# Squares of z summed by ScalarE itself, in eight operations, in the attention stage of a graph network

**Trace summary.** The page is one execution under the profiler, slowest core; times in us unless marked ns, Lnnn a source line. Parts: engine busy times, 40 slices in busy tenths (PEclk is TensorE's granted clock), DMA queues, the critical chain, the costliest instruction groups (busy, mean ns, idle before and its releaser), DMA issues. The chain is left out here.

```text
span 3923.8 us, 43184 instructions
## 1 busy us (share of the span) xinstructions
PE 2534.2 (65%) x12369; PEld 1796.5 (46%) x12369; DVE 2714.2 (69%) x5779; ACT 1497.0 (38%) x2672; POOL 2542.6 (65%) x2554
## 2 busy tenths in 40 slices
PE   6888888868887849999958888842222245433232
PEld 3555555544444435555537777732222234322221
DVE  6777655568887457887856877758999968633333
ACT  4555555545555525555534444422222212100000
POOL 4444444445777746666637777767777577677776
PEclk9999988886565567777769999975555555555555
DMA  4545444441222222232214444446677557411111
GB/s 125 171 166 173 166 166 145 163 170 55 62 65 69 57 55 73 79 78 73 74 37 145 146 134 128 140 152 210 221 238 238 196 182 232 126 37 38 37 38 29
DMA packets 256064, 479.08 MB, mean 122 GB/s; under 512 B 94546, under 2 KB 142004, under 8 KB 242902
## 3 DMA queue, kind: packets, MB, share of 16 engines
q1 hardware_dynamic: 173190, 375.37, 27.9%
q0 software_dynamic: 81536, 100.77, 10.7%
q10 hardware_dynamic: 1104, 0.20, 0.0%
HBM read 274.20 MB, written 204.95 MB: 122 GB/s over the span
## 5 line engine op out<-in xcount | busy, mean ns | idle before, releaser
L2110 POOL DMA_INDIRECT h_rows<-H,src_row x392 | 378.0, 964 | 175.1 <-issue 110.0
L866 POOL DMA_INDIRECT ends<-in_norm_x,dst_edge x196 | 193.5, 987 | 361.6 <-DMA messages<-ends 315.8
L2154 PE MATMUL pT<-ident,h_scaled 128*64 128x128 f32 x392 | 104.0, 421 | 430.5 <-DVE h_scaled L2308 430.5
L2154 PE MATMUL pT<-ident,x_src 128*64 128x128 f32 x196 | 52.0, 421 | 398.3 <-DVE x_src L2327 398.3
L2168 PE MATMUL pW<-w_biased,running 65*128 65x64 f32 x1176 | 278.1, 418 | 48.0 <-DVE running L2300 44.9
L1370 POOL DMA_INDIRECT XA<-x_rows,scat_down_x x196 | 195.6, 998 | 172.3 <-DVE x_rows L1648 122.5
L2168 PEld LDWEIGHTS pW<-w_biased,running 65*128 65x128 f32 x1176 | 265.2, 330 | 84.4 <-DVE running L2300 81.7
L2308 DVE TENSOR_TENSOR h_scaled<-h_rows,pR 128x256 f32<-128x256 f32 x98 | 40.4, 412 | 356.2 <-DMA h_rows<-H,src_row 356.2
L2154 PEld LDWEIGHTS pT<-ident,h_scaled 128*64 128x64 f32 x392 | 57.3, 169 | 452.0 <-DVE h_scaled L2308 444.7
L1362 POOL DMA_INDIRECT src_own_rows<-T,src_slot x196 | 202.5, 1033 | 90.6 <-issue 58.2
L892 POOL DMA_INDIRECT T<-x_rows,scat_dst x196 | 198.3, 1012 | 85.6 <-issue 58.0
(11 more groups left out here) (390 smaller groups left out, 7972.7 us busy)
## 6 DMA issues: line engine op xcount, KB each, us to landing
XA<-fill_tile SPq DMA_DIRECT2D x50, 1024.0 KB
x_and_sum<-XA SPq DMA_DIRECT2D x50, 1024.0 KB, 4.8
T<-y SPq DMA_DIRECT2D x50, 528.0 KB
x_tile<-T SPq DMA_DIRECT2D x50, 528.0 KB
x_turned<-in_x_turned SPq DMA_DIRECT2D x50, 512.0 KB
X2B<-y SPq DMA_DIRECT2D x50, 512.0 KB, 2.9
x_dense<-X2B SPq DMA_DIRECT2D x50, 512.0 KB, 6.2
out<-y SPq DMA_DIRECT2D x50, 512.0 KB, 4.9
```

The costliest lines, as they stand in the source:

```text
L866: pool.indirect_dma_start(ends[:, b, t, ND:XS], None, g["in"]["norm_x"], bass.IndirectOffsetOnAxis(g["dst_edge"][:, col], 0)).then_inc(got ...
L2110: pool.indirect_dma_start(hs[:, b, t, :], None, H12[k], bass.IndirectOffsetOnAxis(g["src_row"][:, col], 0)).then_inc(got_h[k][b], 16)
L2154: last = pe.transpose(pT[m % 2][0:H, t * P:(t + 1) * P], src[:, c % 2, t, :], g["ident"][:, :])
```

**Starting point.**

| what | before |
|---|---|
| time, median of 3 runs (lowest to highest) | 3918.85 us (3914.97 to 3937.01) |
| the profiled execution: time, span | 3926.22 us, 3923.8 us |
| busy in the span: VectorE / GpSimd / TensorE / ScalarE | 2714.2 / 2542.6 / 2534.2 / 1497.0 us |
| first and last start of the z squares (49 chunks) | 1454.3 and 2033.5 us |
| 1500 to 2000 us, busy in each 100 us: TensorE | 92.35, 91.32, 91.63, 92.00, 89.65 us |
| the same: VectorE | 78.75, 79.90, 80.98, 78.87, 82.00 us |
| the same: ScalarE | 51.10, 51.62, 54.14, 51.52, 52.83 us |
| the same: granted TensorE clock, share of full speed | 0.74, 0.77, 0.77, 0.75, 0.78 |

**Task.**

```python
q, k, v = ((feats @ W + b).reshape(n, 4, 16) for W, b in ((Wq, bq), (Wk, bk), (Wv, bv)))
score = exp(clip(sum(k[src] * q[dst], -1) / sqrt(64), -5, 5))
wv = segment_sum(v[src] * score[..., None], dst, n) / (segment_sum(score, dst, n)[..., None] + 1)
h = feats @ Wf + bf + wv.reshape(n, 64) @ Wo + bo
ln = (h - mean(h)) * rsqrt(var(h) + eps) * gamma + beta
x = layernorm(x + (h + ln))          # the second norm
```

**Patch.** ScalarE's one square over 8 x 64 columns becomes eight squares of 64 columns, one for each group, and each leaves the sum of its row in the group's column of `st`. VectorE's reduce over the z squares goes away; VectorE waits for ScalarE's sums of chunk n-2 ahead of the variance step instead. The squares themselves are still written to `zsq`, which nothing reads any more.

```diff
             def square_z(i):
                 act.wait_ge(zc_r, i + 1)
                 act.wait_ge(root.variance_ready, i + 1)
-                act.activation(zsq[:, :, :], zc[:, i % 2, :, :], ACT.Square).then_inc(zsq_r, 1)
+                for t in range(2 * CT):
+                    last = act.activation(zsq[:, t, :], zc[:, i % 2, t, :], ACT.Square, accum_out=st[:, 0, 2 * CT + t:2 * CT + t + 1])
+                last.then_inc(zsq_r, 1)
...
-            def sum_z_squares(i):
-                dve.wait_ge(zsq_r, i + 1)
-                root.link(dve, dve.tensor_reduce(st[:, 0, 2 * CT:4 * CT], zsq[:, :, :], AX.X, ALU.add))
-
...
                     if chunk(n - 1):
                         sum_h_squares(n - 1)
+                    if chunk(n - 2):
+                        dve.wait_ge(zsq_r, n - 1)
                     root.variance(dve)
...
-                if chunk(n - 1):
-                    sum_z_squares(n - 1)
                 if chunk(n + 2):
                     multiply(n + 2)
```

**Forecast.** It took the attention stage's round of waits between three engines as the bound. Costs of +24 us (taken as likelier, part given back) or -7 us in 24 fast chunks led to 3933 us, range 3904 to 3956; no exact sum given.

**Outcome.** New time over old: 1.0092, so slower.

The changed kernel takes 3961.24 us (median of 4 runs, 3942.71 to 3978.28), the kernel before beside it 3921.84 us; the ratio is 1.0092, 95% interval 1.0065 to 1.0119. The profiled execution took 3955.71 us, its span is 3953.8 us, against 3923.8 us before.

The account below looks back on a forecast made before the run.

Parts of the forecast that it names:

- The sign: Whole kernel: slower by over 0.5% given 0.42, within 0.5% 0.48, faster by over 0.5% 0.10.
- ScalarE is 1.5 to 3.0 us longer: Attention stage, per chunk just ahead of ScalarE's copy of the turned rows: eight small operations replace one of 0.63 us.
- the dear case: Each sum's read-out costs one more smallest operation: eight squares take 3.6 us, fast-chunk products delayed 1.7 us, +24 us in all.
- the cheap case: Eight squares take 2.0 to 2.2 us; fast-chunk products delayed 0.3 us, still some 0.3 us saved, -7 us in all.
- this delay: Fast attention chunks: products wait for ScalarE's later copy, 1.7 us less VectorE's 0.7 us lateness, 24 x 1.0 = +24 us.
- VectorE's reduce can only be a gain, of 16 us at most: Attention stage: removing 0.66 us per chunk counts only in 24 fast chunks, where VectorE reaches the next sums late.
- in low-clock chunks the saving becomes waiting: About half the attention chunks: VectorE already waits about 2.5 us for keys and values after the reduce, so nothing is gained.
- Part of it given back where the longer ring falls in with the low clock: Attention stage: some of the likelier +24 us is recovered at TensorE's low clock; no separate size given.
- the ring: Attention stage, chunks of about 12 us: VectorE, TensorE and ScalarE wait for each other in a round, sums to sums.
- The rival on the other side: Attention stage: read-out is free and the round of waits shortens by most of the reduce, 3908 us; no separate chance given.

**Why the prediction was right about the sign and wrong about the cause and the size.**

The prediction was 3933 us, range 3904 to 3956, with most of the chance on within 0.5% and more on slower than on faster; measured were 3961 us. The sign was met by a mechanism that it did not have, so that much was luck.

The main cause: taking the reduce off VectorE leaves TensorE at its low clock for longer. In the attention stage the low clock held for 407 us instead of 276, the high one for 215 instead of 303, and 131 more minus 88 less is the 43 us by which the stage grew. With VectorE's reduce taken away alone and ScalarE's one square kept, the kernel took 3961.5 us; with the reduce put back as dead work beside ScalarE's eight squares it took 3931.7 us, ratio to before 1.0006 (0.9980 to 1.0031). That the clock carries it shows in single chunks: at the low clock they take 15.8 us in both kernels, and at the high clock 9.8 us without the reduce and 10.1 with it, so that at equal clock the change would gain. It shows too in a run that gave TensorE more work: with its queries matmul issued twice the low clock shrank to 148 us and the changed kernel took 3873.6 us.

Point by point:

- "ScalarE is 1.5 to 3.0 us longer" for the eight squares, the dear case (3.6 us for all eight) taken as the likelier: the term was mis-sized. The eight squares with their read-outs took 2.0 us, the cheap case, because each read-out of 187 ns lies under the next square. The products then waited 0.27 us for the copy, as the cheap case had it (0.3 us).
- That this delay, through ScalarE's copy for which TensorE's products wait, sets the loss (+24 us): wrong. With the squares moved behind the copies, where ScalarE sits idle, the kernel took 3962.1 us, no less.
- That VectorE's reduce can only be a gain, of 16 us at most, and that in low-clock chunks the saving becomes waiting: this is the step that failed. The reasoning took the share of low chunks, about half, as fixed. The runs showed that it moves with the schedule: the low clock held for 407 us of the stage instead of 276; 2 of 22 low stretches lasted over 20 us before, 14 of 20 after. Each long stretch holds about one chunk of 15.8 us where the kernel before has one of about 12, so 12 more of them make some 45 us by estimate, for a stage that grew by 43. The saving itself was as the cheap case had it, 0.3 us in a high chunk.
- "Part of it given back where the longer ring falls in with the low clock" (the ring is the round of waits of the three engines on each other in a chunk): turned round. The clock did not hide a cost of the engines; it made the cost.
- The rival on the other side, that the ring gets shorter: present, but not seen in the time. From the mixed-weights products to VectorE's sums of h, one pair of high chunks took 2.52 us instead of 2.88. With TensorE's queries matmul issued twice in both kernels, which keeps the clock high for more of the stage, the change does win: 3873.6 us against 3922.1.

What stays open is why the clock rises with some of the products with the mixed weights and not with others. In all 14 long stretches TensorE is shown busy from end to end. What the traces do show is a regularity. In the six kernels without the second queries matmul, 124 low stretches, the clock rose with the first such products after the fall wherever they began 2.7 to 4.8 us or 6.08 us and more after it, and passed them by wherever they began 1.5 to 2.65 us or 5.3 to 6.06 us after it. The kernel before has nearly all of its products on the right side (6.1 to 6.7 us), by little. Without the reduce TensorE waits 0.14 us or nothing ahead of its queries matmul instead of 0.61 us, and 14 of 20 times the products come too soon for it. This is read from the traces: no run moved the products alone. It also fits the run with the reduce put back at the end of VectorE's step, behind 2.9 us of its other work: the kernel still took 3956.7 us, with 12 long stretches, so it isn't VectorE's load as such.

**What to carry to other kernels.**

Where the page shows TensorE's clock between its two levels in a stage that TensorE nearly fills, the share of low clock is a result of the schedule and not a constant: cost a change per chunk at each level, and then give the share itself a wide range, because even removing work can move it (here 276 to 407 us of a stage). To tell such a case from a real cost, compare single chunks at equal clock, and put the removed work back as dead work. If a short wait of TensorE precedes the falls, filling it with a harmless repeat of its own matmul is worth one run: here it brought 88 us in the changed kernel (3961.2 to 3873.6 us), and nothing in the kernel before (ratio 0.9999).

**What the runs showed of the hardware that was not expected.**

- Dead work on VectorE, 0.66 us per chunk with a result that nothing reads, was worth 30 us of 3960 (3961.2 to 3931.7 us; ratios to the kernel before 1.0092 and 1.0006), through TensorE's clock and although it makes a high chunk 0.3 us longer; behind 2.9 us more of VectorE's work in the step it was worth nothing that counts (3956.7 us).
- In the attention stage of the two kernels the clock rose only around the end of one kind of matmul, the 128-row products with the mixed weights: 2.0 to 4.1 us after their start, in 42 of 42 rises. TensorE was shown busy without a gap for 23.7 us at a granted clock of 0.51. The Trainium skill, "TensorE: Matmul & The Clock Gate", section "What's actually happening", says that "the default state is throttled, and activity releases the throttle". That the low clock shrank from 407 to 148 us when TensorE's wait was filled with a second queries matmul agrees with it; the long low stretches under a TensorE that is shown busy do not follow from it.
- ScalarE's summing square of 128x64 takes 0.24 us from start to start with its read-out included, so eight of them (2.0 us) cost about three times one square of 128x512 (0.63 us).
